# Dequantising the first half of w1 in place, and moving two small pieces of work forward, in an attention and feed-forward layer

**Profile.** The page is one execution under the profiler, slowest core; times in us unless marked ns, Lnnn a source line. Parts: engine busy times, 40 slices in busy tenths (PEclk is TensorE's granted clock), DMA queues, the critical chain, the costliest instruction groups (busy, mean ns, idle before and its releaser), DMA issues.

```text
span 905.0 us, 17513 instructions; the slowest of 8 cores (896.2 to 905.0 us)
## 1 busy us (share of the span) xinstructions
PE 848.7 (94%) x5867; PEld 446.6 (49%) x5944; DVE 404.7 (45%) x765; ACT 360.6 (40%) x604; POOL 258.1 (29%) x309
## 2 busy tenths in 40 slices
PE   3989789999999999997899899999999999999996
PEld 2636346666666666664344344444444444444442
DVE  5212578888888887776732543000420013200133
ACT  2338345757565656665343110431104411143101
POOL 3336523333333333222200064200432005310041
PEclk9999899999999999999899999999999999999999
DMA  8999988877877776699989932400123002110011
GB/s 258 324 318 302 217 178 210 208 208 188 214 203 206 210 178 180 211 285 249 299 281 309 319 95 93 93 1 1 66 75 93 1 1 93 47 47 1 1 71 46
DMA packets 84162, 144.33 MB, mean 159 GB/s; under 512 B 48458, under 2 KB 48714, under 8 KB 82924
## 3 DMA queue, kind: packets, MB, share of 16 engines
q1 hardware_dynamic: 84012, 143.07, 56.0%
q0 software_dynamic: 64, 0.13, 0.1%
HBM read 98.75 MB, written 33.69 MB: 146 GB/s over the span
## 4 chain that ended last, share of the span: by engine, by line
PE 71%; DMA 16%; DVE 4%; issue 4%; SPq 2%; POOL 1%; ACT 1%; DVEq 0%; POOLq 0%; ACTq 0%
PE pb L773 24%; PE up L741 12%; PE pb L628 9%; PE pb L613 8%; PE op L741 6%; DMA q2i<-q 5%; PE pb L599 5%; PE up L658 2%; DMA wsb<-Wo 2%; DMA xr<-x 2%; DMA w_d<-dqw 2%; DMA wsb<-WxT 2%; DMA wsb<-Wr 2%; DMA wsa<-Wk 1%; PE up L642 1%
## 5 line engine op out<-in xcount | busy, mean ns | idle before, releaser
L773 PE MATMUL pb<-fw,fh 128*128 128x512 bf16 x1003 | 220.9, 379 | 3.4 <-DVE fw L953 2.4
L773 PEld LDWEIGHTS pb<-fw,fh 128*128 128x128 bf16 x1024 | 100.1, 98 | 123.5 <-issue 3.2
L741 PE MATMUL up<-fxn,fw 128*128 128x512 bf16 x651 | 149.5, 379 | 0.7
L1010 DVE SCALAR_TENSOR_TENSOR ft<-pb,ft 128x512 f32<-128x512 f32 x32 | 22.1, 690 | 233.5 <-PE pb L773 229.3
L741 PEld LDWEIGHTS up<-fxn,fw 128*128 128x128 bf16 x664 | 65.0, 98 | 78.3
L1168 ACT ACTIVATE fh<-up,colt 128x512 bf16<-128x512 f32 x83 | 57.0, 687 | 101.9 <-PE up L741 101.9
L1184 ACT ACTIVATE fo<-ft,rs 128x1024 f32<-128x1024 f32 (+1 forms) x17 | 20.1, 1187 | 184.2 <-POOL rs L1300 184.2
L741 PE MATMUL op<-fxn,fw 128*128 128x512 bf16 x322 | 76.8, 379 | 0.3
L1290 POOL TENSOR_SCALAR rs<-mv 128x1 f32<-128x1 f32 x16 | 3.6, 227 | 238.1 <-DVE mv L1020 238.0
L613 PE MATMUL pb<-wM,xn_fm 128*128 128x512 bf16 x241 | 61.4, 388 | 7.8 <-DVE xr L918 5.8
L943 DVE SCALAR_TENSOR_TENSOR dqw<-dqi,sc 128x1024 bf16<-128x1024 int32 x48 | 57.4, 1215 | 15.1 <-DMA w_d<-dqw 15.1
(11 more groups left out here) (109 smaller groups left out, 1087.2 us busy)
## 6 DMA issues: line engine op xcount, KB each, us to landing
dqi<-q SPq DMA_DIRECT2D x58, 512.0 KB, 6.7
w_d<-dqw SPq DMA_DIRECT2D x48, 256.0 KB, 4.3
xr<-x SPq DMA_DIRECT2D x16, 512.0 KB, 5.4
u_d<-xr SPq DMA_DIRECT2D x16, 512.0 KB, 7.6
fw<-w_d SPq DMA_DIRECT2D x4, 2048.0 KB, 13.8
fu<-u_d SPq DMA_DIRECT2D x16, 512.0 KB, 4.3
out<-fo SPq DMA_DIRECT2D x15, 512.0 KB, 2.9
xb<-x SPq DMA_DIRECT2D x14, 512.0 KB, 4.9
```

Source lines behind the costliest of these rows:

```text
L741: ins = e.matmul(bank, fw1[:, c0:c0 + 128], fx[:, 512 * k:512 * (k + 1)], start=(k == 0), stop=(k == KSL - 1), skip_group_check=True)
L773: ins = e.matmul(pb[i % 4], fh[:, 512 * k + 128 * j:512 * k + 128 * (j + 1)], fw2[:, D * k + 512 * hf:D * k + 512 * (hf + 1)], start=(k == ...
L1010: e.scalar_tensor_tensor(out=tl, in0=pb[i % 4], scalar=0.5, op0=ALU.mult, in1=tl, op1=ALU.add).then_inc(s_t, 1)
```

**Old kernel.**

- median of 3 runs: 908.1 us (905.86 to 910.68)
- the profiled execution: 906.55 us, slowest core's span 905.0 us
- spans of the 8 cores: 896.2 to 905.0 us
- busy: TensorE: 848.7 us (94%)
- busy: VectorE, ScalarE, GpSimd: 404.7, 360.6, 258.1 us
- DMA: 144.33 MB, 159 GB/s on average
- chain that ended last: TensorE 71%, DMA 16%, VectorE 4%, issue 4%

**Reference program.**

```python
xn = layernorm(x)
w = sigmoid(xn @ Wx @ Ww + bw)            # per head and channel
k, v, r = xn @ Wk, xn @ Wv, sigmoid(xn @ Wr)
# recurrence over tokens, 16 heads of 64:
state = (1 - w_t)[:, None] * state + k_t[:, None] * v_t[None, :]
y_t = r_t @ state
u = x + layernorm(y @ Wo)
h = silu(layernorm(u) @ w1 + b1)          # w1 = (q1 - 128) * s1, int32 q1, 1024 x 4096
out = u + layernorm(ffn_residual + 0.5 * (h @ w2 + b2))   # w2 = (q2 - 128) * s2; residual: layernorm(u)
```

**Patch.**

- The tile order becomes w1's tiles 16 to 31, w2's tiles 0 to 15, then w1's tiles 0 to 15. The first 32 are stored as before. The last 16 are written straight into `fw1`, where Wk (tiles 0 to 7) and Wr (tiles 8 to 15) lay, after the last matmul that reads those; their store and the reload of blocks 0 and 1 are gone.
- Tiles per slot, slots 0 to 15: before 0, 2, then 3 in each of nine slots, 4, 4, 4, 4, 3; after 0, 2, 2, then 3 in each of eight, 2, 2, 6, 4, 6.
- In slot 14 the LayerNorm's scale and shift of the first feed-forward group goes ahead of the last dequantisations and the state update.
- The reload of block 2 goes behind slot 15's dequantisations in the sync engine's order.
- The first residual load goes ahead of the loads of the scale tables, as soon as its memory is free; the load of x for six slots later goes behind the residual load.
- GpSimd computes `rt0`'s second half of slot 0 right after the first, ahead of the last four casts of Wo.

```diff
-DQ_N = [0, 2] + [3] * 9 + [4] * 4 + [3]
+DQ_T = list(range(16, 48)) + list(range(16))
+NST = 32
+DQ_N = [0, 2, 2] + [3] * 8 + [2, 2, 6, 4, 6]
...
         k_transpose(e, 0)
+        e.wait_ge(s_cp, 28)
+        xr_load(e, 0)
         e.wait_ge(d_scl, 32)
         e.dma_start(out=sc1[:, :], ...
         e.dma_start(out=sc2[:, :], ...
         for s in range(NCH):
-            if s + 6 < NCH:
-                x_load(s + 6)
             for c in XT[s]:
                 if s:
                     xn_transpose(e, c)
             if s == 0:
                 e.wait_ge(s_cp, 32)
-            if s >= 3:
-                e.wait_ge(d_u[s % 3], 16 * (s // 3))
-            e.dma_start(out=xr[s % 3][:, :],
-                        in_=x[L * s:L * (s + 1), :]).then_inc(d_xr[s % 3], 16)
-            if s == 0:
                 for t in range(3):
                     dq_load(e, t)
-            if s == 13:
-                e.wait_ge(s_mm["K"], 32)
-                w1_load(e, 0)
+            else:
+                xr_load(e, s)
+            if s + 6 < NCH:
+                x_load(s + 6)
...
-            if s == 15:
-                e.wait_ge(s_mm["Z"], 32)
-                w1_load(e, 2)
...
             for t in DQ[s][1:]:
                 dq_store(e, t)
-            if s == 14:
-                w1_load(e, 1)
+            if s == 15:
+                e.wait_ge(s_mm["Z"], 32)
+                w1_load(e, 2)
...
+    def dq_store(e, n):
+        t = DQ_T[n]
+        e.wait_ge(s_dq, n + 1)
+        if n < NST:
+            dst = w1_d if t < 32 else w2_d
+            e.dma_start(out=dst[:, D * (t % 32):D * (t % 32 + 1)],
+                        in_=dqw[n % 2][:, :]).then_inc(d_dqw[n % 2], 16)
+        if n + 3 < NDQ:
+            dq_load(e, n + 3)
...
     def tensor_f1(e, g, n, bank):
         if g == 0 and n % 8 == 0:
-            e.wait_ge(d_w1[n // 8], 16)
+            if n < 16:
+                e.wait_ge(s_dq, NST + n + 8)
+            else:
+                e.wait_ge(d_w1[n // 8], 16)
...
+    def vector_dequant(e, n):
+        b, t = n % 2, DQ_T[n]
...
+        if n >= NST:
+            if t % 8 == 0:
+                kd = "KR"[t // 8]
+                e.wait_ge(s_mm[kd], 32)
+            dst = fw1[:, D * t:D * (t + 1)]
+        else:
+            if n >= 2:
+                e.wait_ge(d_dqw[b], 16 * (n // 2))
+            dst = dqw[b][:, :]
...
         vector_pe(e, s, 1)
         fill(5)
+        if s == NCH - 2:
+            vector_fx(e, 0)
         dequant(1)
-        dequant(3)
+        dequant(5)
         if s + 1 < NCH:
             vector_state(e, s)
-        if s == NCH - 2:
-            vector_fx(e, 0)
...
             if n == NW0:
                 gpsimd_r0(e, 0, 0)
+                gpsimd_r0(e, 0, 1)
...
             if s:
                 gpsimd_ln3(e, s - 1)
-            gpsimd_r0(e, s, 1)
+                gpsimd_r0(e, s, 1)
```

More of the change, by code:

```diff
@@ L404, in sync_prog, with xr_load @@
                 dq_store(e, t)
-            if s == 14:
-                w1_load(e, 1)
+            if s == 15:
+                e.wait_ge(s_mm["Z"], 32)
+                w1_load(e, 2)
         sync_ffn(e)
+    def xr_load(e, s):
+        if s >= 3:
+            e.wait_ge(d_u[s % 3], 16 * (s // 3))
+        e.dma_start(out=xr[s % 3][:, :],
+                    in_=x[L * s:L * (s + 1), :]).then_inc(d_xr[s % 3], 16)
     def xn_transpose(e, c):
@@ L429, in attn_stores, with dq_load @@
                     in_=xn2b[c % 2][:, :]).then_inc(d_n[c % 2], 16)
-    def dq_load(e, t):
+    def dq_load(e, n):
+        t = DQ_T[n]
         if t < 32:
@@ L436, in dq_load @@
             src = q2[128 * (t - 32):128 * (t - 31), :]
[L437 to L445, removed]
+        e.dma_start(out=dqi[n % 3][:, :], in_=src).then_inc(d_dqi[n % 3], 16)
+    def dq_store(e, n):
+        t = DQ_T[n]
+        e.wait_ge(s_dq, n + 1)
[5 more added lines that the diff above has]
+            dq_load(e, n + 3)
     def fx_load(e, g):
@@ L452, in w1_load @@
         for t in range(2):
-            e.wait_ge(d_dqw[t], 16 * 4 * (b + 1))
+            e.wait_ge(d_dqw[t], 16 * 4 * (b - 1))
         e.dma_start(out=fw1[:, 8192 * b:8192 * (b + 1)],
@@ L476, in sync_ffn @@
         for t in range(2):
-            e.wait_ge(d_dqw[t], 16 * NDQ // 2)
+            e.wait_ge(d_dqw[t], 16 * NST // 2)
         for b in range(4):
@@ L933, in vector_u @@
                         op0=ALU.mult, op1=ALU.add).then_inc(s_v3, 1)
-    def vector_dequant(e, t):
-        b = t % 2
-        if t == 0:
+    def vector_dequant(e, n):
+        b, t = n % 2, DQ_T[n]
+        if n == 0:
             e.wait_ge(d_sc, 32)
-        e.wait_ge(d_dqi[t % 3], 16 * (t // 3 + 1))
-        if t >= 2:
-            e.wait_ge(d_dqw[b], 16 * (t // 2))
+        e.wait_ge(d_dqi[n % 3], 16 * (n // 3 + 1))
+        if n >= NST:
[7 more added lines that the diff above has]
+            dst = dqw[b][:, :]
         scl = sc1[:, D * (t // 8):D * (t // 8 + 1)] if t < 32 else sc2[:, :]
-        e.scalar_tensor_tensor(out=dqw[b][:, :], in0=dqi[t % 3][:, :], scalar=-128.0, op0=ALU.add,
+        e.scalar_tensor_tensor(out=dst, in0=dqi[n % 3][:, :], scalar=-128.0, op0=ALU.add,
                                in1=scl, op1=ALU.mult).then_inc(s_dq, 1)
@@ L951, in vector_dequant2 @@
             for b in range(2):
-                e.wait_ge(d_dqw[b], 16 * NDQ // 2)
+                e.wait_ge(d_dqw[b], 16 * NST // 2)
         e.scalar_tensor_tensor(out=fw2[:, D * k:D * (k + 1)], in0=q2i[m % NQ2][:, :],
```

**Forecast.** TensorE, busy for 94% of the span, was taken to bound the kernel. From 908.1 us, minus 7 at the entry, minus 4 in slots 13 to 15, plus 2 for the late reload: 899 us, 8 times in 10 between 888 and 909.

**Outcome.** Run time went up by 0.56%.

The changed kernel takes 913.1 us where the kernel before, run beside it, takes 907.9 us (medians): a ratio of 1.0056, 95% interval 1.0042 to 1.0071. It is about 5 us slower, although it moves 8.4 MB less (135.94 MB, where the page of before has 144.33 MB). The profiled execution's span is 911.4 us against 905.0 us, on the slowest core of each, which is core 6 both times.

The account below looks back on a forecast made before the run.

Parts of the forecast that it names:

- 7 us saved at the entry: Entry of the attention slots: TensorE's waits for the residual and rt0 shrink, with less slow clock, about 7 us.
- 4 us saved in slots 13 to 15: Slots 13 to 15: fewer stores and reloads and an earlier LayerNorm, against more dequantisations in slot 13, save about 4 us.
- I count 2 us for it: Behind slot 15's dequantisations: the third w1 block, 2 MB, loads later, after which w2 traffic follows; 2 us given back.
- That stores and two 2 MB reloads disappear: Slots 13 to 15: stores of dequantised tiles, one holding VectorE 6.29 us, and two reloads go; part of 4 us.
- The wait before the first feed-forward block: Before the first feed-forward block: the earlier LayerNorm takes about 2 us out of the 3.6 us wait.
- the risk: Slot 13: six dequantisations instead of four on three load buffers make VectorE wait for loads; no separate size given.
- 4.4 us for the residual: Entry: TensorE's wait for the first residual update vanishes, as its load goes ahead of the scale tables; 4.4 us.
- 1.8 us of slow clock behind it: Entry: the eight matmuls after the residual wait no longer run at a fallen clock; about 1.8 us.
- 1.5 us for rt0: Entry: 1.5 us of the 2.6 us wait for rt0 is saved, since pev, also needed, ends about that much earlier.
- a microsecond or two: Entry: the first dequantisation waits for the same crowded queue and may keep a microsecond or two of the gain.
- The way to the slower side: Slots 14 and 15 each delayed some 5 us, later w2 traffic 6 us more: about 914 us; slower given 0.11.

**Why the prediction was wrong.**

The prediction was 899 us, from 7 us saved at the entry, 4 us saved in slots 13 to 15, and 2 us given back because the third 2 MB block of w1 is now reloaded behind slot 15's dequantisations. The kernel became about 5 us slower.

**The main cause is the place of that reload.** The changed kernel with the reload put back to the head of slot 15 has a ratio of 1.0000 (0.9986 to 1.0014) to the kernel before, where the changed kernel has 1.0056 (1.0042 to 1.0071). The kernel before with only that reload moved behind slot 15's stores has 1.0048 (1.0032 to 1.0064). Undone or done alone, it is worth 4 to 5 us. Put back, it also brings the last w2 tile 6.4 us earlier (509.6 instead of 516.0 us, medians of the eight cores).

**The step that failed is "I count 2 us for it", the price of the late reload.** The prediction saw the mechanism: the reload now stands ahead of the w2 traffic, whose end already held the second matmul by 2.4 us. It put 2 us on it where the two runs measured 4 to 5 us, and it gave no working for the 2 us. Two things were missing from the term.
- The stretch behind slot 15 was nearly full, 302 GB/s at a DMA share of 0.95 in the kernel before, so the block's 2 MB (2.1 million bytes) take 6 to 7 us there. On the slowest core the first w2 tile dequantised in place came at 478.8 us instead of 474.0 us and the last released TensorE at 519.9 us instead of 516.0 us, while TensorE itself reached the second matmul 3 us earlier. Its wait for w2 tiles became 8.4 us instead of 2.4 us. The first tile, after and before (start us, us, what, and in brackets VectorE's wait):

```profile
478.82 2.36 DVE L968 SCALAR_TENSOR_TENSOR fw<-dqi,sc 128x1024 bf16<-128x1024 int32 x2 [13.88 <-DMA dqi<-q]
```

```profile
473.97 1.23 DVE L953 SCALAR_TENSOR_TENSOR fw<-dqi,sc 128x1024 bf16<-128x1024 int32 x1 [5.62 <-DMA dqi<-q]
```

- The prediction forgot the clock behind the wait. In the changed kernel TensorE was busy for only 2.4 of the 10 us up to 520 us, the granted clock over 510 to 530 us was 0.74 where it had been 1.00, and the next 47 matmuls took 12.81 us instead of 10.30 us: 2.5 us more, because the clock stayed at the level of 1.2 GHz (0.50) from 515 to 525 us instead of 2.4 GHz. The Trainium skill's page "TensorE: Matmul & The Clock Gate", section "HAM oscillation", describes this pattern, matmuls that restart at the lower clock after a wait for transfers; this trace agrees with it by those 2.5 us.

**That stores and two 2 MB reloads disappear was true, and no run shows a gain from it.** The kernel moved 135.94 MB instead of 144.33 MB. But the traffic vanished from slots 13 to 15, where the DMA share fell from 1.02 to 0.65, and the full stretch behind them got more instead of less. In this kernel saved bytes count where the queue is what is waited for.

**Slots 13 to 15 gave nothing where 4 us were forecast.** From slot 13's output projection to the second matmul the median core took 119.4 us before and 120.0 us after (118.8 us with the reload put back). The wait before the first feed-forward block fell as forecast, from 3.6 to 0.6 us on the slowest core. VectorE's waits for stores went as well, but six tiles on three load buffers brought a wait for a load into slot 13: 3.6 us, where the store had held it for 4.9 us. With two more tiles to dequantise there, the state update came at 411.70 us instead of 411.84 us. In slot 13, after and before:

```profile
409.32 2.46 DVE L958 SCALAR_TENSOR_TENSOR fw<-dqi,sc 128x1024 bf16<-128x1024 int32 x2 [3.58 <-DMA dqi<-q]
```

```profile
410.70 1.22 DVE L943 SCALAR_TENSOR_TENSOR dqw<-dqi,sc 128x1024 bf16<-128x1024 int32 x1 [4.87 <-DMA w_d<-dqw]
```

What the slots gave and took can be followed on the median core. Its state update was 4.8 us ahead of the kernel before in slot 12 and level with it in slot 13 (409.6 against 409.7 us). Its output projections were 2.7 us ahead in slots 13 and 14, only 0.7 us in slot 15, and it reached the second matmul 2.1 us ahead. So slot 13 cost about 2 us, and the work behind it won about 1.4 us back. That the six tiles are the cause fits the two waits above, but no run changed them alone. That VectorE would now wait for loads the prediction had named as the risk.

**The entry gave a third of its 7 us.** The kernel before with the entry's changes alone has a ratio of 0.9972 (0.9956 to 0.9988), about 2.5 us. The prediction's 7 us were 4.4 us for the residual, 1.8 us of slow clock behind it and 1.5 us for rt0, less a microsecond or two for the queue, which is 5.7 to 6.7 us by its own terms. The two waits that it wanted removed, 4.4 us and 2.6 us, did go. But TensorE's waits from 90 to 136 us fell only from 9.7 to 7.0 us in the median of the eight cores, since 5.7 us of waits for the masked product `pev` came in. The queue is full there (a DMA share of 1.02 to 1.12 from 84 to 120 us in the kernel before), and the next transfers in it were then waited for. On core 6 of the changed kernel VectorE waits 4.36 us for the first int32 tile and 4.26 us for the transposed x, and TensorE waits behind it:

```profile
115.84 1.22 DVE L958 SCALAR_TENSOR_TENSOR dqw<-dqi,sc 128x1024 bf16<-128x1024 int32 x1 [4.36 <-DMA dqi<-q]
...
123.05 1.87 DVE L849 TENSOR_SCALAR xn_fm<-xn_fm,colt 128x128 bf16<-128x128 bf16 x8 [4.26 <-DMA xn_fm<-xn_tm]
```

```profile
118.94 0.64 PE L688 MATMUL op<-pev,vtm 128*64 128x128 bf16 x8 [3.32 <-DVE pev L891]
...
120.59 3.60 PE L633 MATMUL pb<-xn_fm,wR 128*128 128x256 bf16 x16
...
128.76 5.24 PE L604 MATMUL pb<-wO,yfm 128*128 128x512 bf16 x15 [0.24 <-issue]
```

On this core the slow clock was not saved but moved: the 15 matmuls of slot 2's output projection take 5.24 us and took 3.40 us before. Here the granted clock from 100 to 136 us was 0.81 instead of 0.88; in the median of the eight it was 0.91 instead of 0.89. Of the 4.3 us that the median core was ahead at that group's start, 2.7 us were left at slot 13. With slot 1's dequantisations taken out and the int32 loads put later, TensorE waited for the transposed k instead, about 3 us in the median and 5.9 us on the slowest core. The prediction had allowed "a microsecond or two" for the queue.

**The way to the slower side came out in its time, but for half its reason.** It named 914 us, from bursts of five dequantisations that delay the state and LayerNorm chain by 5 us in each of slots 14 and 15, and later w2 traffic at 6 us. The second half happened: TensorE's wait for w2 tiles grew by 6.0 us on the slowest core. The first did not: behind slot 13 the median core gained, and only slot 13 cost it about 2 us. That 913.1 us lies so near to 914 us is partly luck, since the entry too gave 2.5 us and not the 7 us that this sum counts.

**What stays open.** With the reload early the changed kernel has 1.0000, although its entry alone is worth 0.28%: the dequantisation in place, which was the point of the change, then adds nothing to the entry. In the traces this kernel reaches the second matmul 2.1 us earlier than the kernel with the entry alone (499.7 against 501.8 us, medians), but the last w2 tile is ready at the same time (509.6 against 509.7 us). So it waits longer there, up to 4.7 us against up to 2.5 us, and its clock falls on four cores against one. What sets the end of the w2 traffic was not found. Moving two w2 blocks (2 MB) out of that stretch as well brought 0.9974 (0.9957 to 0.9992), but the last tile came no earlier (509.6 us) and TensorE arrived 2.7 us later, half of that already before the two programs differ. That the queue behind slot 15 swallowed the gain is therefore argued, not shown.

**What to carry to other kernels.**

Before counting saved bytes, find the stretch in which the queue is what TensorE waits for, and look whether the change takes bytes out of it or puts bytes into it; here a 2 MB reload put into a full stretch instead of one with room made the last tile 6.4 us later, about its whole transfer time, although the rest of the change saved four times its bytes. Price a wait on TensorE together with the clock behind it (here 3.9 us of later release and 2.5 us of slower matmuls). Where a queue is full, moving one load ahead moves the wait to the next load in line: follow the list of what is behind it before booking the whole wait as a gain.

**What the runs showed of the hardware that was not expected.**

A small extra wait can cost more in clock than in waiting. In the kernel before with only the reload of w1's third block moved later, the last w2 tile released TensorE 0.7 us later on its slowest core than on the slowest core of the kernel before (516.71 against 515.99 us), but the two spans differ by 3.4 us (908.4 against 905.0 us). The granted clock was 0.77 and 0.89 in the two stretches of 10 us around that release, where the kernel before shows 1.00 over both. Core 4 of the same execution got its last tile later still, at 517.14 us, after waits of 3.2 us in all with a longest of 1.4 us, where the slowest core waited 3.6 us with a longest of 2.0 us. Its clock stayed at 1.00 and its span was 906.2 us, 2.2 us shorter.
